# Moving the gates' exponent on ScalarE and the gates' products on TensorE at the end of the first stage

### What does this kernel compute?

```python
v_direct = _short_conv(hidden_states @ Wv.T, conv_v).reshape(b, l, H, DV)
beta = jax.nn.sigmoid(hidden_states @ Wb.T)
...
local_s = _fir(v_direct, fir_s)
local_m = _fir(v_direct, fir_m)
local_l = _fir(v_direct, fir_l)
logits = jnp.einsum('bld,hpd->blhp', hidden_states, gate_w) + gate_b
temp = jnp.exp(log_temp).reshape(1, 1, H, 1)
probs = jax.nn.softmax(logits / temp, -1)
probs = probs * (1.0 - 5.0 * eps) + eps
o = probs[..., 0:1] * local_s + probs[..., 1:2] * local_m + probs[..., 2:3] * local_l + probs[..., 3:4] * delta_out + probs[..., 4:5] * v_direct
```

### What does the change do?

On ScalarE `gates_exponent()` (a Tanh and an Exp on the gates) moves from behind `a_win_out(3, 1)` to behind `a_silu(3, 7)`, the last silu of the first stage. On TensorE `fir_gates(0)` and `fir_gates(1)` move from ahead of `fir_tile(0)` to behind `fir_tile(3)`. Nothing else is changed; the waits inside each function are the same.

```diff
-            a_vb(3, 2); a_win_out(3, 1); gates_exponent(); a_win_out(3, 2); a_vb(3, 3); a_silu(3, 4); a_win_out(3, 3); a_silu(3, 5); a_silu(3, 6)
-            a_silu(3, 7); a_vb(3, 4); a_win_out(3, 4); a_win_out(3, 5); a_vb(3, 5); a_win_out(3, 6); a_vb(3, 6); a_vb(3, 7); a_win_out(3, 7)
+            a_vb(3, 2); a_win_out(3, 1); a_win_out(3, 2); a_vb(3, 3); a_silu(3, 4); a_win_out(3, 3); a_silu(3, 5); a_silu(3, 6); a_silu(3, 7)
+            gates_exponent(); a_vb(3, 4); a_win_out(3, 4); a_win_out(3, 5); a_vb(3, 5); a_win_out(3, 6); a_vb(3, 6); a_vb(3, 7); a_win_out(3, 7)
...
-            a_win(3, 7); fir_gates(0); fir_gates(1); fir_tile(0); fir_tile(1); fir_tile(2); fir_tile(3); fir_tile(4); fir_tile(5); fir_tile(6)
+            a_win(3, 7); fir_tile(0); fir_tile(1); fir_tile(2); fir_tile(3); fir_gates(0); fir_gates(1); fir_tile(4); fir_tile(5); fir_tile(6)
```

### What did one profiled run look like?

The page is one execution under the profiler, slowest core; times in us unless marked ns, Lnnn a source line. Parts: engine busy times, 40 slices in busy tenths (PEclk is TensorE's granted clock), DMA queues, the critical chain, the costliest instruction groups (busy, mean ns, idle before and its releaser), DMA issues. The chain is left out here.

```text
span 530.7 us, 23791 instructions
## 1 busy us (share of the span) xinstructions
PE 479.1 (90%) x9588; PEld 391.6 (74%) x9588; DVE 386.0 (73%) x1001; ACT 337.7 (64%) x965; POOL 329.2 (62%) x411
## 2 busy tenths in 40 slices
PE   0899969999999999899989999999978999989984
PEld 0788747777777777777778888888766788878763
DVE  3699995568888975785848888769576567675763
ACT  5599994214454674565748778586756577776763
POOL 5888403784236880598343589755578787657543
PEclk9999997999999999999989999999999999998998
DMA  9995343999634555345554453544544434243101
GB/s 274 243 279 188 123 160 110 219 200 223 161 52 85 101 133 90 51 81 115 91 115 76 99 96 72 138 72 84 96 69 83 107 80 101 60 93 83 43 20 40
DMA packets 155740, 61.11 MB, mean 115 GB/s; under 512 B 125040, under 2 KB 147440, under 8 KB 155632
## 3 DMA queue, kind: packets, MB, share of 16 engines
q1 hardware_dynamic: 155632, 59.61, 50.7%
HBM read 40.62 MB, written 18.95 MB: 112 GB/s over the span
## 5 line engine op out<-in xcount | busy, mean ns | idle before, releaser
L1124 DVE SCALAR_TENSOR_TENSOR arena<-bank,small,arena 128x256 f32<-128x256 f32 x192 | 91.2, 481 | 10.8 <-ACT arena L764 5.8
L515 POOL TENSOR_TENSOR seq<-seq 128x256 f32<-128x256 f32 x32 | 23.3, 728 | 59.1 <-DVE seq L1105 57.1
L1105 DVE TENSOR_TENSOR seq<-bank,seq 128x384 f32<-128x384 f32 x64 | 34.5, 553 | 18.3 <-PE bank L1495 14.3
L1495 PE MATMUL bank<-arena 128*64 128x192 f32 x512 | 47.3, 331 | 0.2 <-DVE seq L1105 0.2
L542 POOL TENSOR_TENSOR arena<-seq,powers 128x16 f32<-128x16 f32 x16 | 47.0, 2939 | 0.0
L764 ACT ACTIVATE arena<-bank,small 128x256 f32<-128x256 f32 x64 | 29.9, 469 | 25.3 <-PE bank L1556 24.7
L1495 PEld LDWEIGHTS bank<-arena 128*64 128x64 f32 x512 | 34.5, 137 | 9.5 <-issue 4.5
L624 POOL TENSOR_TENSOR arena<-arena,neg_half 128x8 f32<-128x8 f32 x15 | 24.9, 1663 | 25.0 <-DVE arena L1212 24.9
L1556 PE MATMUL bank<-arena,w_q 128*128 128x268 f32 x128 | 34.8, 398 | 1.4 <-DVE arena L1124 1.1
L1556 PE MATMUL bank<-arena,w_k 128*128 128x268 f32 x128 | 35.5, 409 | 0.3 <-DVE seq L1132 0.2
L840 ACT ACTIVATE arena<-arena 128x64 f32<-128x64 f32 x128 | 32.2, 339 | 1.1 <-POOL arena L542 1.1
(11 more groups left out here) (231 smaller groups left out, 1424.7 us busy)
## 6 DMA issues: line engine op xcount, KB each, us to landing
arena<-v_scratch SPq DMA_DIRECT2D x64, 128.0 KB, 3.1
arena<-fl SPq DMA_DIRECT2D x32, 192.0 KB, 5.1
arena<-fms SPq DMA_DIRECT2D x32, 192.0 KB, 5.7
arena<-xnT_scratch SPq DMA_DIRECT2D x32, 134.0 KB, 3.1
gram_scratch<-arena SPq DMA_DIRECT2D x32, 128.0 KB, 2.7
arena<-x SPq DMA_DIRECT2D x32, 128.0 KB
out<-arena SPq DMA_DIRECT2D x30, 128.0 KB, 2.6
xnT_scratch<-seq SPq DMA_DIRECT2D x2, 1027.0 KB, 8.1
```

Of the source, the lines that this page charges most:

```text
L1105: nc.vector.tensor_tensor(fprod[:, q % (2 * FPAIRS), :], bank[fir_bank(q)][:, 0:2 * ROW], fgate[:, q // (TILES // 2), :], ALU.mult).then_i ...
L1124: nc.vector.scalar_tensor_tensor(cv[:, t], ps[:, :, j:j + C], conv_w[:, 1 - t // 2, t % 2, j:j + 1], cv[:, t], ALU.mult, ALU.add).then_inc ...
L1495: last = mm(out_[HH[i], 1 - hh], vwin[:, P * pr + 64 * hh + d, :], toep[:, g % NB, :, :, cin, :], start=True, stop=True)
```

### How long did it take before?

| | |
|---|---|
| median of three runs | 535.62 us |
| profiled execution | 532.79 us, span 530.7 us |
| TensorE busy (page, part 1) | 479.1 us, 90% of the span |
| VectorE, ScalarE, GpSimd busy | 386.0, 337.7, 329.2 us |
| granted TensorE clock, mean | 0.982 |
| one product by the gates on VectorE (L1105, 128x384) | 553 ns |
| one addition of a pair of filter tiles on GpSimd (L515) | 728 ns |

### What happened to the run time?

Run time went up by 0.83%.

The changed kernel takes 538.50 us (median of 22 executions, 534.36 to 545.22) against 535.19 us (22 executions, 529.10 to 540.76) before. The ratio is 1.0083, 95% interval 1.0061 to 1.0105: slower by 0.8%, some 3.3 to 5.6 us, where 1.2 us were forecast. Ratios here leave out disturbed executions, those over 1.5% above the fastest of their kernel, and the first trace after the change happens to be one of those (545.22 us); it is read only for the stretch to 195 us, and a second one (540.55 us) stands beside it.

The account below looks back on a forecast made before the run. ScalarE's list bounds the last transposes, TensorE (90% busy) nearly everything behind; the earlier first tile against gates' products and copies behind four tiles sums to +0.5 to +2.5 us, likeliest +1.2: 536.8 us, range 532.8 to 539.5.

Parts of the forecast that it names:

- the place: Handover from first stage to filters, about 76 to 95 us; a shift lasting beyond 95 us arrives almost whole.
- the direction: Whole kernel: slower, by +0.5 to +2.5 us, likeliest +1.2.
- the gain on ScalarE: Handover: second table load (1.28 us) leaves; last windows copy about 1.3 us sooner, first tile near 84.7, not 86.27 us.
- the sum: Handover's gains and losses together: +0.5 to +2.5 us, likeliest +1.2.
- "if" of another microsecond: First filter tiles: if they run at the lower clock level, another microsecond goes.
- how much is given back: Filters: some of 2 us returned, as GpSimd had waited 1.81 us for transposes; about 1.1 us later there.
- GpSimd's pairs: Filters: TensorE, four tiles ahead, stalls on the gates' products, then on these, 1.5 us each.

### Why was the prediction only partly right?

**Right: the place, the direction, and the gain on ScalarE.** It said that a late handover from the first stage to the filters reaches the end almost whole. With the start of the filters put off by 3.5 us by idle products on TensorE and nothing else changed, VectorE's steps were 3.5 to 3.7 us late from there to 195 us. Behind that point this is not shown: the whole kernel was 8.3 us slower. It said that taking the 1.28 us table load for the next silu out of the stretch starts the first tile some 1.6 us sooner; the first tile came 1.4 us sooner, counted from the start of the gates' softmax. The Trainium skill, "ScalarE: Activation LUTs", section "What ACT_TABLE_LOAD costs", gives about 1283 ns for such a load, and the trace agrees with 1.28 us. It adds a drain of about 1380 ns; here the next activation started 0.02 us behind the load, and the measurement decides.

**Right: moving the gates' products is what makes the first multiplication late.** They had run in TensorE's wait for the last copies of the first stage, almost free, and no tile can be multiplied until they are copied out. Behind the tiles they and their copies are paid in full: 2.25 us from their start to the first multiplication in the first trace after, where 2.1 us were forecast.

**Wrong: the clock was an extra, not part of the sum.** The prediction charged 2.7 us for the four tiles now ahead of the gates' products, the price at full clock, and put the half clock into an "if" of another microsecond. The four tiles took 4.17 and 5.39 us in the two traces of the changed kernel, the first time mostly and the second time wholly at the 1.2 GHz level. With TensorE's pauses filled, so that the clock stayed at 1.00, they took 2.82 us and the first multiplication came 1.5 us sooner. The clock had fallen in TensorE's pause before the change as well, but in all three traces of the kernel before it was back at full 12.4 to 12.9 us behind the start of the softmax, ahead of the first tile at 13.6 to 13.8 us; keeping it up in the old order moved the first multiplication by 0.0 us. In the two traces after the change it was back at 14.9 and 18.2 us, and the first tile started at 12.1 us. The change puts the tiles where the clock can still be at half level, and leaves TensorE an idle 1.02 us ahead of them. Whether that pause decides when the clock comes back is not settled: with only the gates' products moved it was back at 11.7 us when they stood behind four tiles, and at 15.9 us when they stood behind two. The Trainium skill, "TensorE: Matmul & The Clock Gate", Part 1, says that how many products run slow varies between runs of the same kernel; the traces agree: the same four tiles took 4.17 us in one execution and 5.39 us in the other.

**Wrong: how much is given back.** The first addition on GpSimd was forecast 2.1 us late with 1.0 us given back by the first transposes of the sums. It was 3.8 us late (19.50 against 15.73 us behind the start of the softmax), and the transposes 3.2 us: 0.5 us given back. The forecast took 1.0 us from the end of the gates' copies to that addition, where the trace before had 1.46 us (86.97 to 88.43 us). And it took GpSimd's pairs as the limit for what is given back. But TensorE had done its four tiles and stood still 1.48 us for the first multiplication, and from there the eight remaining tiles ran without a pause, 5.67 us, so the transposes follow the first multiplication by 6.3 us where it was 6.9 us before. GpSimd's old wait of 1.81 us for the transposes only shrank to 1.26 us. Along TensorE's list the 3.2 us add up: the first tile 1.4 us sooner, four tiles 1.35 us longer by the clock, 2.95 us for the gates' products and the pause behind them, and some 0.3 us more for the twelve tiles. The term that the sum lacked is thus above all the clock.

**The parts.** With only the exponent moved, the gates' last step on VectorE ended 13.0 us behind the start of the softmax in place of 10.1, TensorE waited 1.96 us for it, and the kernel was 2.4 us late at 195 us and 1.0064 (1.0037 to 1.0092) of before. With only the gates' products moved it was 2.7 us late at 195 us. Together they don't add up: the tiles hide the exponent's late result and the first tile starts sooner, but at half clock. With the tiles at full clock both times, moving the exponent as well (and filling TensorE's pauses) brought the first multiplication from 17.87 to 16.88 us: the saved table load is worth about 1.0 us there, and the half clock takes it back.

**The main cause.** The filters' first multiplication waits for gates' products that the change took out of an idle wait of TensorE and put behind four tiles, at a place where the clock was still at half level in both traces. That makes it 3.9 to 5.5 us late (90.42 us in place of 86.56 us on a common scale, in the first trace) and hands 3.6 to 4.9 us to the rest, which covers the measured 4.4 us (0.83% of 535.19, interval 3.3 to 5.6), where 1.2 us were forecast. In the first trace about 1.5 us of it is the clock (in the second about 3 us) and about 2 us the order; what remained at 195 us with the clock kept up was 1.7 us. What the scan behind 200 us adds or takes could not be told from its own scatter; the clock stood at half level there once more, near 205 us, in one of the two traces after the change and in none of the three before.

### What carries over to other kernels?

A short job on which the next stage's first result depends is cheapest in the wait that ends the stage before; moved behind the stage's own first work it is paid in full, and a deep look-ahead doesn't help, as the producer only stands still once its buffers are full. Before pricing work that moves towards an engine's pause, look at the granted clock in the rows there and charge that level in the sum, not as an extra. And a step that is put off to save a table load makes late whatever needs its result: with the exponent alone moved, the gates' last step on VectorE ended 2.9 us later, and the 1.28 us load saved did not pay for it.

### What did the runs show that was not expected?

- The same kernel's second trace had four tiles at 5.39 us in place of 4.17 us; and two tiles took 2.83 us where four took 2.82 us in another order. In this stretch the clock, not the count of tiles, sets the time.
- Three kernels with 15 to 35 identity products at the handover ended 4 to 5 us later than their handover accounts for; the one with no late handover at all still took 1.0089 of before. Keeping TensorE busy to hold its clock did not pay. In the traces the clock stood at 0.50 to 0.66 from 205 to 215 us instead, and VectorE's steps lost 3.6 to 4.6 us there; why the clock fell there is open.
- Three traces of one kernel agree within 0.3 us to 195 us and differ by up to 3.8 us at 260 us: a single trace says nothing on this kernel's scan to less than some microseconds.
